# Token stage with its steps reordered and x added onto the turned convolution by accumulating DMAs from POOL

**Profiler page.** One profiled execution on the slowest core, in us unless ns is written; L12 is line 12 of the kernel. 1 busy time (PEld: TensorE's weight loads), 2 busy tenths in 40 slices (PEclk: granted clock), 3 DMA queues, 4 the chain that ended last, 5 costly groups with the idle time before them and its releaser, 6 DMA issues.

```text
span 1230.6 us, 49073 instructions; the slowest of 8 cores (1215.0 to 1230.6 us)
## 1 busy us (share of the span) xinstructions
PE 659.2 (54%) x19593; PEld 496.7 (40%) x19593; DVE 913.3 (74%) x2116; ACT 765.4 (62%) x1560; POOL 772.9 (63%) x1713
## 2 busy tenths in 40 slices
PE   0055555565555455545445664566666665666364
PEld 0044444343344334434334443565555553333121
DVE  4789999999999997898898964678887761111065
ACT  2489999999898897789788984344454431000010
POOL 3699999999998897788787942566666650000000
PEclk9998555555555555555555555678888887776698
DMA  8955457546654762643643500132333328787889
GB/s 213 320 220 210 162 187 256 186 154 237 212 192 153 264 191 100 247 174 134 242 174 140 192 4 19 53 111 96 119 111 109 108 78 275 258 280 246 258 292 357
DMA packets 70163, 225.64 MB, mean 183 GB/s; under 512 B 4080, under 2 KB 8304, under 8 KB 69808
## 3 DMA queue, kind: packets, MB, share of 16 engines
q1 hardware_dynamic: 63024, 204.68, 48.1%
q10 hardware_dynamic: 6912, 17.83, 4.1%
HBM read 196.28 MB, written 26.21 MB: 181 GB/s over the span
## 4 chain that ended last, share of the span: by engine, by line
PE 27%; issue 23%; POOL 20%; DVE 11%; DMA 9%; ACT 7%; SPq 1%; ACTq 1%; DVEq 0%; POOLq 0%
PE ps L494 15%; POOL arena_g L1043 15%; DMA arena_w<-weight 6%; ACT arena_g L712 3%; DVE arena_w L926 3%; DMA arena_g<-rest_tiles 3%; PE ps L583 2%; PE ps L554 2%; PE ps L651 2%; DVE ln_st L849 1%; PE ps L604 1%; ACT arena_w L752 1%; PE ps L536 1%; DVE arena_g L1009 1%; PE ps L607 1%
## 5 line engine op out<-in xcount | busy, mean ns | idle before, releaser
L494 PE MATMUL ps<-arena_g,arena_w 32*32 32x128 f32 x16384 | 377.9, 411 | 318.7 <-issue 254.6
L494 PEld LDWEIGHTS ps<-arena_g,arena_w 32*32 32x32 f32 x16384 | 291.0, 135 | 405.4 <-issue 377.8
L1043 POOL TENSOR_SCALAR arena_g<-arena_w,ln_r,ln_nmr 128x128 f32<-128x128 f32 x538 | 236.4, 460 | 7.5 <-POOL ln_nmr L1035 7.5
L878 DVE BATCH_NORM_STATS2 y_st<-arena_w 128x6 f32<-128x512 f32 x392 | 239.9, 670 | 0.2 <-issue 0.2
L1043 POOL TENSOR_SCALAR arena_g<-arena_g,ln_r,ln_nmr 128x128 f32<-128x128 f32 x538 | 237.3, 462 | 4.1 <-POOL ln_nmr L1035 3.6
L678 ACT ACTIVATE arena_w<-ps 128x2048 f32<-128x2048 f32 x112 | 185.1, 1653 | 59.6 <-PE ps L494 55.5
L849 DVE BATCH_NORM_STATS2 ln_st<-arena_w 128x6 f32<-128x256 f32 x512 | 169.7, 407 | 12.6 <-DMA arena_w<-rest_tiles 12.6
L849 DVE BATCH_NORM_STATS2 ln_st<-arena_g 128x6 f32<-128x256 f32 x512 | 169.6, 407 | 9.8 <-DMA arena_g<-rest_tiles 9.8
L712 ACT ACTIVATE arena_g<-arena_w,ln_nmr,ln_r 128x128 f32<-128x128 f32 x418 | 167.7, 485 | 8.9 <-POOL ln_nmr L1035 8.8
L712 ACT ACTIVATE arena_g<-arena_g,ln_nmr,ln_r 128x128 f32<-128x128 f32 x418 | 167.9, 486 | 8.3 <-POOL ln_nmr L1035 7.6
L1091 POOL TENSOR_TENSOR arena_g<-arena_g,arena_w 128x1024 f32<-128x1024 f32 x31 | 73.4, 2367 | 26.6 <-ACT arena_g L745 24.5
(11 more groups left out here) (130 smaller groups left out, 1044.5 us busy)
## 6 DMA issues: line engine op xcount, KB each, us to landing
arena_g<-rest_tiles SPq DMA_DIRECT2D x28, 2048.0 KB, 15.2
arena_w<-rest_tiles SPq DMA_DIRECT2D x27, 2048.0 KB, 8.7
arena_w<-weight SPq DMA_DIRECT2D x32, 1024.0 KB, 9.4
arena_w<-own_x SPq DMA_DIRECT2D x32, 512.0 KB, 5.0
out<-arena_g ACTq DMA_DIRECT2D x31, 512.0 KB, 10.7
arena_w<-own_tiles SPq DMA_DIRECT2D x4, 2048.0 KB, 8.7
arena_g<-own_tiles SPq DMA_DIRECT2D x4, 2048.0 KB, 12.0
m_scratch<-arena_w SPq DMA_DIRECT2D x16, 512.0 KB, 3.0
```

Source lines behind the costliest of these rows:

```text
L494: last = pe.matmul(half[S * j:S * j + S, w * 512 + b * COLS:w * 512 + (b + 1) * COLS], pw[rows, j * QUADS + q, :], z[g % 2][rows, :, :, (4 ...
L878: dve.bn_stats(y_st[g % 2][:, t, b, :, :].rearrange("p h t -> p (h t)"), src).then_inc(y_dve, 1)
L1043: last = pool.tensor_scalar(home(n)[:, k, :, :], raw(n)[:, k, :, :], ln_r[i][:, s:s + 1], ln_nmr[i][:, s:s + 1], ALU.mult, ALU.add)
```

**Timings so far.**

- Median of 3 runs: 1229.03 us (1228.34 to 1232.05)
- The profiled execution's own time: 1232.33 us
- Span of its slowest core: 1230.6 us (cores 1215.0 to 1230.6)
- VectorE (DVE) busy: 913.3 us, 74%
- POOL busy: 772.9 us, 63%
- ScalarE (ACT) busy: 765.4 us, 62%
- TensorE (PE) busy: 659.2 us, 54%
- own_x loads: 32 of 512 KB

**Reference program.**

```python
# x: (256, 128, 32, 32) float32
def _L0_conv_ref(x, P, lam, gamma, beta):
    y = jnp.einsum('bchw,ckh->bckw', x, P)
    y = lam[0] * y
    y = jnp.where(y >= 0, y, 0.2 * y)
    mean = jnp.mean(y, axis=(0, 2, 3))
    var = jnp.mean(jnp.square(y), axis=(0, 2, 3)) - jnp.square(mean)
    yn = (y - mean[None, :, None, None]) * rsqrt(var + 1e-5)[None, :, None, None]
    return gamma * yn + beta                       # per channel

def _L0_ffn_ref(x, gate_w, gate_b, weight1, weight2):   # E=64 experts, K=8
    logits = jnp.einsum('bsd,ed->bse', x, gate_w) + gate_b
    probs = softmax(logits, axis=1)                # over the 1024 tokens
    vals, idx = top_k(probs.transpose(0, 2, 1), K) # 8 tokens of each expert
    pooled = jnp.einsum('bked,bke->bed', gathered, topv)
    h = gelu([pooled, 1] @ weight1)                # per expert
    out = [h, 1] @ weight2                         # per expert
    weighted = jnp.einsum('beo,bke->bkeo', out, topv)
    return scatter_add(weighted at the 8 tokens)

x = x + _L0_conv_ref(_ln_c(x), ...)   # _ln_c: layer norm over the channels
t = tokens(x)                         # (256, 1024, 128)
t = t + _L0_ffn_ref(_ln_t(t), ...)    # _ln_t: layer norm over the channels
```

**Patch.** The order of work in `step2` is changed on every engine. On VectorE both turns of y come right behind the scaling of the logits and ahead of the maximum, and both images' statistics follow it; the variance's scale and offset are now computed on POOL. On ScalarE both affine passes come first, then both copies, then the exponentials. On TensorE the two images of a pair are turned into two different pairs of PSUM banks (the second shares those of the logits), and the pooling matmuls of a pair run one step later, at the start of the step; the steps number one more. The three x buffers, SyncE's loads and POOL's adds are gone: POOL issues, for each image, a DMA from `own_x` in DRAM that adds onto the image's slot in SBUF. These count up four semaphores in turn.

```diff
--- before.py
+++ after.py
...
@@ -273,11 +272,10 @@
         ht_taken = sem("ht_taken")
         res_out = [sem(f"res_out{i}") for i in range(2)]
         oin_here = sem("oin_here")
-        xb_here = [sem(f"xb_here{i}") for i in range(XB)]
         m_out = [sem(f"m_out{i}") for i in range(2)]
         ty_ready = sem("ty_ready")
         t_ready = sem("t_ready")
-        x1_sum = sem("x1_sum")
+        x1_sum = [sem(f"x1_sum{i}") for i in range(4)]
         tx_ready = sem("tx_ready")
         tx_copied = sem("tx_copied")
         tx_stats = sem("tx_stats")
@@ -340,9 +338,15 @@
 
             wait_for(eng, z_ready, GROUPS * (u // GPC - 1))
 
+        def wait_summed(eng):
+
+            for i in range(4):
+                wait_for(eng, x1_sum[i], 16 * (B // 4))
+
         def run_phase2(step, start):
-            for p in range(start, NP + 2):
-                step(p, first=p + 2 < NP, early=0 <= p + 1 < NP, mid=0 <= p < NP, late=1 <= p <= NP, last_=p >= 2)
+            for p in range(start, NP + 3):
+                step(p, first=p + 2 < NP, early=0 <= p + 1 < NP, mid=0 <= p < NP, late=1 <= p <= NP,
+                     later=2 <= p <= NP + 1, last_=3 <= p)
 
         @block.sync
         def _(sp):
@@ -386,13 +390,6 @@
                 for i in range(2):
                     load_late(g, i)
 
-            def load_xb(n):
-                if n >= XB:
-                    wait_for(sp, x1_sum, n - XB + 1)
-                else:
-                    wait_normed(sp, GPC * (CHUNKS - 1) + 1)
-                sp.dma_start(xb[n % XB], own_x[n, :, :]).then_inc(xb_here[n % XB], 16)
-
             def store_m(q):
                 wait_for(sp, m_ready, q + 1)
                 sp.dma_start(m_dram[q, :, :], mm_[q % 2]).then_inc(m_out[q % 2], 16)
@@ -401,7 +398,7 @@
                 if g == 0:
                     wait_for(sp, pool_ready, NP - 2)
                 elif g == 1:
-                    wait_for(sp, x1_sum, B)
+                    wait_summed(sp)
                     wait_for(sp, m_ready, NP)
                     wait_for(sp, pool_ready, NP)
                 else:
@@ -417,18 +414,11 @@
                 sp.dma_start(w2[g % W2_RING], weight2[EG * g:EG * g + EG, 0:HID, :].rearrange("e (p k) o -> p e k o", k=HC)).then_inc(
                     w2_here[g % W2_RING], 16)
 
-            for n in range(XB):
-                load_xb(n)
-            for q in range(NP):
-                for n in (2 * q + XB, 2 * q + XB + 1):
-                    if n < B:
-                        load_xb(n)
-                if q == NP - 1:
-                    wait_for(sp, x1_sum, B)
-                    sp.dma_start(b1_rows[0:E, :], weight1[:, P, :]).then_inc(bias_here, 16)
-                    sp.dma_start(b2_rows[0:E, :], weight2[:, HID, :]).then_inc(bias_here, 16)
-                if q >= 1:
-                    store_m(q - 1)
+            for q in range(1, NP):
+                store_m(q - 1)
+            wait_summed(sp)
+            sp.dma_start(b1_rows[0:E, :], weight1[:, P, :]).then_inc(bias_here, 16)
+            sp.dma_start(b2_rows[0:E, :], weight2[:, HID, :]).then_inc(bias_here, 16)
             load_w1(0)
             load_w2(0)
             store_m(NP - 1)
@@ -525,20 +515,20 @@
             pspt = banks(1, 1)[:, 0:P]
             pst = banks(2, 2).rearrange("p (k c) -> p k c", k=8)
             psm = banks(4, 2).rearrange("p (k m) -> p k m", k=8)
+            psx = [pst, psm]
             pslt = banks(6, 2)
 
-            def step2(p, first, early, mid, late, last_):
+            def step2(p, first, early, mid, late, later, last_):
                 def turn_x1(q, b):
 
-                    wait_for(pe, x1_sum, 2 * q + b + 1)
-                    wait_for(pe, tx_copied, 2 * q + b)
+                    n = 2 * q + b
+                    wait_for(pe, x1_sum[n % 4], 16 * (n // 4 + 1))
                     for k in range(8):
-                        last = pe.transpose(pst[:, k, :], slot(2 * q + b)[:, k * P:k * P + P], ident[:, :])
+                        last = pe.transpose(psx[b][:, k, :], slot(2 * q + b)[:, k * P:k * P + P], ident[:, :])
                     last.then_inc(tx_ready, 1)
 
                 def logits(q, b):
 
-                    wait_for(pe, ls_done, q)
                     for k in range(8):
                         for h in range(0, P, E):
                             last = pe.matmul(psm[h:h + E, k, b * E:b * E + E],
@@ -553,36 +543,39 @@
                     for k in range(8):
                         last = pe.transpose(pslt[:, k * P:k * P + P], ls[:, k, :], ident[:, :])
                     last.then_inc(lt_ready, 1)
+                if later:
+
+                    wait_for(pe, mt_taken, p - 1)
+                    wait_for(pe, pl_done, p - 2)
+                    for k in range(8):
+                        for b in range(2):
+                            last = pe.matmul(psy[b * E:b * E + E, 0:P], mt[:, k, b * E:b * E + E],
+                                             x1t[(p - 2) % 3, b][:, k, :], start=(k == 0), stop=(k == 7))
+                    last.then_inc(pool_ready, 1)
                 if early:
 
                     wait_for(pe, mt_taken, p - 1)
                     turn_x1(p + 1, 0)
+
+                    wait_for(pe, ls_done, p + 1)
+                    turn_x1(p + 1, 1)
                 if last_:
 
-                    wait_for(pe, pl_done, p - 1)
-                    wait_for(pe, pt_taken, p - 2)
+                    wait_for(pe, pl_done, p - 2)
+                    wait_for(pe, pt_taken, p - 3)
                     pe.transpose(pspt, pl, ident[:, :]).then_inc(pt_ready, 1)
-                if early:
-                    turn_x1(p + 1, 1)
                 if late:
 
                     wait_for(pe, m_ready, p)
-                    wait_for(pe, tx_copied, 2 * p + 4 if early else 2 * NP)
+                    wait_for(pe, tx_copied, 2 * p + 3 if early else 2 * NP)
                     for k in range(8):
                         last = pe.transpose(pst[:, k, :], mm_[(p - 1) % 2][:, k * P:k * P + P], ident[:, :])
                     last.then_inc(mt_ready, 1)
                 if early:
+
+                    wait_for(pe, tx_copied, 2 * p + 4)
                     logits(p + 1, 0)
                     logits(p + 1, 1)
-                if late:
-
-                    wait_for(pe, mt_taken, p)
-                    wait_for(pe, pl_done, p - 1)
-                    for k in range(8):
-                        for b in range(2):
-                            last = pe.matmul(psy[b * E:b * E + E, 0:P], mt[:, k, b * E:b * E + E],
-                                             x1t[(p - 1) % 3, b][:, k, :], start=(k == 0), stop=(k == 7))
-                    last.then_inc(pool_ready, 1)
 
             run_phase2(step2, -2)
 
...
@@ -749,10 +742,14 @@
 
                     wait_for(act, pool_ready, q - 2)
                     wait_for(act, tx_stats, 2 * (q - 2))
-                    act.activation(x1t[q % 3, b].rearrange("p k c -> p (k c)"), pst, ACT.Copy).then_inc(tx_copied, 1)
-
+                    act.activation(x1t[q % 3, b].rearrange("p k c -> p (k c)"), psx[b], ACT.Copy).then_inc(tx_copied, 1)
+
+                if first:
+                    scaled_y(p + 2, 0)
+                    scaled_y(p + 2, 1)
                 if early:
                     copy_x1(p + 1, 0)
+                    copy_x1(p + 1, 1)
                 if mid:
 
                     wait_for(act, nb_ready, p + 1)
@@ -760,26 +757,20 @@
                     wait_for(act, inv_ready, p)
                     act.activation(ex, pslt, ACT.Exp, bias=small[:, 1:2], accum_out=small[:, 2:3]).then_inc(e_done, 1)
                     act.activation(ex8, mx8, ACT.Exp, bias=small[:, 1:2]).then_inc(e8_done, 1)
-                if early:
-                    copy_x1(p + 1, 1)
-                if first:
-                    scaled_y(p + 2, 0)
-                if first:
-                    scaled_y(p + 2, 1)
                 if last_:
-                    wait_for(act, pt_ready, p - 1)
-                    act.activation(pooled[:, :, 2 * (p - 2):2 * (p - 2) + 2].rearrange("p e b -> p b e"),
+                    wait_for(act, pt_ready, p - 2)
+                    act.activation(pooled[:, :, 2 * (p - 3):2 * (p - 3) + 2].rearrange("p e b -> p b e"),
                                    banks(1, 1)[:, 0:P].rearrange("p (b e) -> p b e", b=2), ACT.Copy).then_inc(pt_taken, 1)
-                if late:
-
-                    wait_for(act, pool_ready, p)
-                    wait_for(act, inv_ready, p)
-                    wait_for(act, pt_ready, p - 1)
-                    act.activation(pl_raw, psy[:, 0:P], ACT.Identity, scale=inv[:, p - 1:p],
+                if later:
+
+                    wait_for(act, pool_ready, p - 1)
+                    wait_for(act, inv_ready, p - 1)
+                    wait_for(act, pt_ready, p - 2)
+                    act.activation(pl_raw, psy[:, 0:P], ACT.Identity, scale=inv[:, p - 2:p - 1],
```

(45 more changed lines are left out.)

**Outcome.** Run time went down by 1.0%.

The changed kernel takes 1219.1 us (1217.6 to 1219.8) where the kernel before, run beside it, takes 1230.8 us. The ratio is 0.9896, 95% interval 0.9866 to 0.9925: about 12 us faster.

What follows compares the result with a forecast made beforehand. The prediction took VectorE to set the pace in the token stage. From 1229 us it took 19.5 us for 15 pairs and added 4 us for the first pair: 1213.5 us, range 1202 to 1232.

Steps and rivals of the forecast that it cites:

- VectorE sets the pace, and its wait for the logits is filled: Token stage: VectorE bounds a 15.0 us pair; both turns of y fill its 1.53 us wait for TensorE's scaled logits.
- 1.3 us a pair kept: Token stage: of 2.2 us a pair leaving VectorE, 1.3 us stay gained after new waits; 19.5 us over 15 pairs.
- one new wait of 0.6 us for ScalarE's copy: Token stage: VectorE waits some 0.6 us because two affine passes of 1.24 us precede the first copy; more when TensorE is slow.
- POOL has room for the issues, the transfers are hidden: Token stage: POOL, freed of two 2.37 us adds, issues the transfers; the loop stays under 13.5 us for landings up to 14 us.
- The prediction's other side: Token stage: transfers taking 18 us make the loop 15.4 us a pair, first pair loses 12 us, total 1247 us; slower: 0.14.
- The first pair loses 4 us: Start of the token stage: nothing hides the accumulating transfer's landing in the first pair, so 4 us are lost.
- The weights start as much earlier as the stage ends: Behind the token stage: the weights start earlier by as much as that stage ends earlier; no separate size given.

**Why the prediction came out in range, and which of its terms did not.**

**The cause of the measured outcome.** The kernel became about 12 us faster (ratio 0.9896) because of the new order of the steps. In the trace VectorE's two turns of y now fill the time in which it waited for TensorE's turn of the logits, 2.19 us a pair on average over the twelve middle pairs of all cores; which other part of the reorder helps was not separated by a run. The accumulating transfers add nothing to the whole time here; they only keep POOL's adds from holding VectorE up in the new order. In the old order they shortened a pair by 0.35 us and lengthened the way to the first match replacement by 3.2 us. Four measurements show what carries the gain: with the new order and POOL's adds the ratio to the kernel before was 0.9987; with the old order and the transfers 0.9981; with the new order, POOL's adds, and two operations of one column on VectorE rewritten to read one tensor in place of two, 0.9867; and with both halves of the change 0.9896.

**"VectorE sets the pace, and its wait for the logits is filled": half right.** The wait is gone in the trace after. But VectorE was idle for 20% of the stretch from 810 to 970 us before and 18% after: it never set the pace alone. With the variance step back on VectorE (0.68 us of work and waiting a pair) a pair took 14.34 us in place of 14.20.

**"1.3 us a pair kept": the term that was mis-sized.** The 15.0 us that the prediction read for a pair holds: the twelve middle distances between match replacements average 15.10 us over all cores. They fell to 14.51, by 0.59 us and not by 1.3. Of VectorE's time, what was to leave did leave: 2.19 us of waiting for the logits, and 0.35 us of waiting and as much work for the variance step. What came in its place was mis-sized. The prediction expected one new wait of 0.6 us for ScalarE's copy, and more when TensorE is slow. The wait for the copy rose by 1.44 us (from 0.23 to 1.67 on average), and a second one of 0.58 us for POOL's inverse root came, which the prediction did not have. (The rest down to 0.59 us lies in short gaps and overlaps of VectorE's instructions.) The cause is that the order closed a ring through four engines. Its length can be added up from rows of the trace after, core 7: from the end of the first image's statistics near 876.4 us, POOL's variance step and root twice take to 880.48, VectorE's scaling to 881.89, TensorE's turn of the logits and its pooling matmuls to 886.72, and its turn of x, the copy (887.95) and 1.4 us of statistics lead to 890.6. That is 14.2 us, one pair. The two turns of y and the second affine pass are not on it: the affine pass ends at 887.42, 0.53 us before the copy can start. The same holds in twelve successive pairs of every core, where the copy waits 0.2 to 1.9 us for TensorE. POOL's part of the ring was tested: with the variance step left out on POOL a pair took 13.29 us and the kernel's ratio was 0.9792. TensorE's part shows where it is slow. In the pair from 878.87 us its granted clock was 0.88 on average, a mixture of its two levels, its turn of the logits and the pooling took 4.6 us, and the pair 14.24. In the pair from 907.15 us it was 0.78, more of the lower level; the two took 5.6 us, and the pair 15.48:

```profile
912.31 3.68 PE L552 MATMUL ps<-arena_w 128*64 128x128 f32 x32
```

```profile
917.47 1.94 ACT L745 ACTIVATE arena_w<-ps 128x1024 f32<-128x1024 f32 x2 [1.77 <-PE ps L527]
```

The ends of the stage took part too, and the prediction had no term for them: the first distance fell from 17.2 to 13.9 us, and the last two, with one step more in the pipeline, rose from 20.7 to 24.9 us together. So over all 15 distances the gain was 0.41 us each (14.61 to 14.20).

**"POOL has room for the issues, the transfers are hidden": right.** In the new order TensorE waits for them only at the start of the stage. They landed in 5.9 us, against 5.0 us for the plain loads, and an issue took 0.86 to 0.93 us of POOL. The prediction's other side, 18 us from issue to landing, did not come.

**"The first pair loses 4 us": right on the spot, wrong in the sum.** TensorE's first turn of x waited 6.85 us before and 11.20 us after (first the kernel before, core 5, then the one after, core 7):

```profile
766.18 1.94 PE L536 MATMUL ps<-ident,arena_w 128*128 128x128 f32 x8 [6.85 <-POOL arena_w L1091]
```

```profile
771.07 1.94 PE L527 MATMUL ps<-ident,arena_w 128*128 128x128 f32 x8 [11.20 <-DMA arena_w<-own_x]
```

Yet the first match replacement came 36.6 us after the first turn of y, in place of 37.8: the new order gave the 4 us back in the first steps. The transfers did cost there: in the old order it came after 41.0 us, and in the new order with POOL's adds and the rewritten operations after 34.1 us.

**"The weights start as much earlier as the stage ends": true, but not all.** The expert stage also got 4.2 us shorter, which no term had. Its cause stays open. The stage took 112.4 to 114.9 us in the four runs of the new order in which VectorE doesn't wait for POOL's adds, and 116.8 to 118.1 us in the other three, with the same code in that stage. The traces show where the time went: on average over the cores TensorE waited 43.2 us for the loads of the weights before and 40.2 after, and was busy 72.9 and 71.6 us. The mean granted clock in it was 0.76 in the three long ones and 0.78 to 0.81 in the four short ones. No run tested what changed either.

So 15.5 us were forecast and 12 measured, by other terms: 6.2 us from the pairs (15 times 0.41) in place of 19.5, 1.2 us won at the start in place of 4 lost, and some 4 us from the stage behind. That the total came out near the forecast is in part luck: the last of these terms is a third of the gain, and no step of the prediction had it.

**What holds VectorE up beside POOL.** Two subtractions and additions of one column took 0.50 and 2.21 us while POOL ran its adds, and ended within 0.02 us of them; with one of the two inputs given as a scalar operand they took 0.21 us beside the same adds. The Trainium skill, "SBUF — State Buffer", section "SBUF: two separate sides", says that a VectorE instruction with two SBUF inputs takes part in a lock of ports against a GpSimd instruction that reads SBUF, and that the later one fully blocks. The trace agrees: the small operation waits for the whole rest of the add, 2.05 us more than its 0.16 us.

**What to carry to other kernels.**

Before filling an engine's wait by a reorder, close the ring that the new order makes through all engines and add it up; the new waits, here 1.40 and 0.58 us, take most of what the old one gave. Look at each step of the ring for the engine that really ends the wait; here TensorE, and not the turns of y beside it, released the copy. Look for VectorE operations on two SBUF tensors, however small, that the reorder puts beside long POOL operations: two operations of one column took 2.4 us more of VectorE a pair, which the profile counts as busy, and cost 0.68 us a pair (14.91 against 14.23). When a change has two halves, time each alone: here each alone was worth nothing that the intervals show, and a third, smaller edit replaced one of them.

**What the runs showed of the hardware that I had not expected.**

- A VectorE operation of 128x1 with two SBUF inputs took 2.21 us instead of 0.16 us beside POOL's 128x1024 adds. VectorE's scaling and turns (one SBUF input each) kept their times beside POOL's work: the scaling 1.23 us, the turns 2.06 to 2.09 us.
- An accumulating transfer of 512 KB into SBUF lands in 5.9 us, where the plain load took 5.0 us, and costs POOL about 0.9 us to issue; it takes a larger share of the DMA engines (51% busy at 110 GB/s in the token stage, against 31% at 108 GB/s before, core 7).
